# Second biases of the experts moved into their loop, biases and base rows moved in the queues, twelve unread products before the first rows

### Which function is being tuned?

```python
# third part, end of it
h = jax.nn.leaky_relu(norm2 @ W1 + b1, negative_slope=LEAKY_ALPHA)
ff = h @ W2 + b2                      # b2 is f2b in the kernel
norm3 = layer_norm(ff + norm2, gamma, beta)
...
# fourth part
gate_scores = jax.nn.softmax(x @ Wg + bg, axis=-1)
topk_scores, topk_idx = jax.lax.top_k(gate_scores, TOP_K)
...
for e in range(NUM_EXPERTS):
    h = jax.nn.gelu(x @ W1[e] + b1[e])
    y = h @ W2[e] + b2[e]             # b2 is e2b in the kernel
    output = output + y * combine_w[..., e:e + 1]
```

### Which lines change?

- The second biases are read into `stage_in` early, for all partitions. Per tile VectorE takes the bias of the tile's expert times the row weights, then adds the two halves of the product: three operations for two. The products, their transposes and the additions to `res` are gone.
- The base rows are stored as soon as a group is normed. SyncE no longer waits for the stored rows ahead of `stage_end`; GpSimd does, ahead of the last expert's weights.
- In the last batch GpSimd issues `load_low(11, 17)` ahead of the two `add_bias`; further low parts are spread between the roots.
- TensorE makes twelve products of 128x512 that nobody reads, after the sorting products. The first rows are transposed ahead of the wait for the low parts. ScalarE runs one unread Gelu after the last negation.

```diff
@@ sync
+            sp.wait_ge(su_tern, 2)
+            vec(stage_in[:].rearrange("p a n -> p (a n)"), e2b.rearrange("e d -> (e d)"), in_b2)
...
+            def store_base(b, g):
+                sp.wait_ge(d_n4, GB * b + g + 1)
+                t = TB * b + G * g
+                sp.dma_start(sum_tiles[:, t:t + G, :], res[:, t:t + G, :]).then_inc(base_stored, 16)
+
             for b in range(B):
                 for g in range(GB):
                     store_split(b, g)
-            sp.wait_ge(d_stored, 16 * GB * B)
+                for g in range(GB):
+                    store_base(b, g)
             stage_end(sp, END_3)
             sp.wait_ge(r_combine, 1)
             sp.dma_start(split_rows[:, D:RW].rearrange("(t p) n -> p t n", p=P), combine[:]
                          ).then_inc(gates_stored, 16)
-            for n in range(NT // 4):
-                sp.wait_ge(r_b2_in, n + 1)
-                sp.dma_start(sum_tiles[:, 4 * n:4 * n + 4, :], res[:, 4 * n:4 * n + 4, :]).then_inc(base_stored, 16)
@@ gpsimd, last batch
-                        d_rsqrt(y, 0, 1)
-                        add_bias(y, 0)
-                        d_rsqrt(y, 1, 1)
-                        add_bias(y, 1)
-                        load_low(11, EARLY * EBLK)
+                        for g in range(GB):
+                            d_rsqrt(y, g, 1)
+                        load_low(11, 17)
+                        for g in range(GB):
+                            add_bias(y, g)
+                        d_rsqrt(y, 0, 2)
+                        load_low(17, EARLY * EBLK)
+                        d_rsqrt(y, 1, 2)
+                        load_low(EARLY * EBLK, EARLY * EBLK + 2)
...
-            load_low(EARLY * EBLK, EARLY * EBLK + LATE)
+            load_low(EARLY * EBLK + 2, EARLY * EBLK + LATE)
...
+            pool.wait_ge(d_stored, 16 * GB * B)
             load_high(E - 1)
             load_low((E - 1) * EBLK, E * EBLK)
@@ scalar
-            act.wait_ge(r_cT_psum, 1)
-            for n in range(NT // 4):
-                last = act.activation(combineT[:, 4 * n:4 * n + 4, :].rearrange("e t p -> e (t p)"),
-                                      ps[0:E, 4 + n, :], ACT.Copy)
-            last.then_inc(r_cT, 1)
             negate((E - 1) * EBLK, E * EBLK)
+
+            act.activation(unread[:], zero_col[:], ACT.Gelu_apprx_tanh)
@@ vector
             def take_y(j, stored):
 
                 u = j[1] % U
-                dve.wait_ge(m_y_psum, j[0] + 1)
+                e = dve.value_load(tile_expert[0:1, bass.ds(j[0], 1)], min_val=0, max_val=E - 1)
...
-                dve.tensor_scalar(rows_out[:, u, :], y[:, 0:D], w, None, ALU.mult)
-                dve.drain()
-                dve.scalar_tensor_tensor(rows_out[:, u, :], y[:, D:2 * D], w, rows_out[:, u, :], ALU.mult, ALU.add
-                                         ).then_inc(m_y, 1)
+                dve.tensor_scalar(rows_out[:, u, :], second_bias[:, bass.ds(e, 1), :].rearrange("p o d -> p (o d)"),
+                                  w, None, ALU.mult)
+                dve.drain()
+                dve.wait_ge(m_y_psum, j[0] + 1)
+                for part in range(2):
+                    last = dve.scalar_tensor_tensor(rows_out[:, u, :], y[:, part * D:(part + 1) * D], w,
+                                                    rows_out[:, u, :], ALU.mult, ALU.add)
+                    if part == 0:
+                        dve.drain()
+                last.then_inc(m_y, 1)
...
-            for n in range(NT // 4):
-                dve.wait_ge(r_b2, n + 1)
-                for h in range(2):
-                    t = 4 * n + 2 * h
-                    r = res[:, t:t + 2, :].rearrange("p j d -> p (j d)")
-                    last = dve.tensor_tensor(r, bank(B2_BANKS[n] + h), r, ALU.add)
-                last.then_inc(r_b2_in, 1)
@@ tensor
-            pe.wait_ge(r_combine, 1)
-            for t in range(NT):
-                last = pe.transpose(ps[0:E, 4 + t // 4, (t % 4) * P:(t % 4 + 1) * P], combine[:, t, :], ident[:])
-            last.then_inc(r_cT_psum, 1)
-            pe.wait_ge(r_cT, 1)
...
-            second_biases(2)
-            pe.wait_ge(r_b2_in, 1)
-            second_biases(3)
+
+            pe.wait_ge(r_expert, 1)
+            pe.wait_ge(high_in[0], 16 * EBLK * len(HIGH_SETS[0]))
+            for k in range(12):
+                pe.matmul(bank(3), ident16[:], expert_w1(ORDER[0], 0)[:, 0, 0:512], start=True, stop=True)
...
             pe.wait_ge(r_expert, 1)
-            pe.wait_ge(r_b2_in, 4)
-            pe.wait_ge(low_in, 16 * EBLK * E)
             tile_in((0, 0), 0)
             tile_in((1, 1), 0)
+            pe.wait_ge(low_in, 16 * EBLK * E)
```

More of the change, by code:

```diff
@@ L110, in gated_blocks_kernel @@
         bg_s = keep("bg_s", [P, E])
-        e2b_s = keep("e2b_s", [E, D])
         zero_col = keep("zero_col", [P, 1])
@@ L199, in gated_blocks_kernel @@
         w2_s = stage_in[:]
+        second_bias = stage_in[:].rearrange("p a n -> p (a n)").rearrange("p (e d) -> p e d", e=E)
         hT = hT_v.rearrange("p (g c n) -> p g c n", g=NG, c=DC)
@@ L287, in gated_blocks_kernel @@
         combine = sb5("combine", [P, NT, E])
-        combineT = sb5("combineT", [E, NT, P])
+        unread = sb5("unread", [P, 1])
         strictly_lower = sb5("strictly_lower", [P, P])
@@ L333, in gated_blocks_kernel @@
         in_vec, in_vec2, in_late = sem("in_vec"), sem("in_vec2"), sem("in_late")
+        in_b2 = sem("in_b2")
         HIGH_SETS = ((0, 1), (2, 3), (4,), (5, 6), (7,))
@@ L373, in gated_blocks_kernel @@
                              "r_code", "r_expert"))
-        r_shift, r_combine, r_cT_psum, r_cT, r_b2, r_b2_in = (sem(n) for n in (
-            "r_shift", "r_combine", "r_cT_psum", "r_cT", "r_b2", "r_b2_in"))
+        r_shift, r_combine = sem("r_shift"), sem("r_combine")
         r_packed = sem("r_packed")
@@ L470, in rows4 @@
             return ap.unsqueeze(1).to_broadcast([P, G, ap.shape[-1]])
-        B2_BANKS = (4, 6, 0, 4)
         LATE = (E - 1 - EARLY) * EBLK
@@ L533, in _ @@
                 mat(dst[:], src, in_late)
-            sp.dma_start(e2b_s[:], e2b).then_inc(in_late, 16)
             for dst, src in ((f2b_s, f2b), (gamma_s, gamma), (beta_s, beta), (bg_s, bg)):
@@ L724, in _ @@
                             add_bias(y, g)
-                    for g in range(GB):
-                        d_rsqrt(y, g, 2)
                     if not last_turn:
+                        for g in range(GB):
+                            d_rsqrt(y, g, 2)
                         load_low(0, 4)
@@ L778, in _ @@
                 gather(j, j % U)
-            pool.wait_ge(base_stored, 16 * (NT // 4))
+            pool.wait_ge(base_stored, 16 * GB * B)
             scatter(0, 0, None)
@@ L1368, in _ @@
             a_inverses(TB + G, G)
-            dve.wait_ge(in_late, 16 * 8)
+            dve.wait_ge(in_late, 16 * 7)
             def c_attended(b, i):
@@ L1709, in take_y @@
                 y, w = bank(1 + 6 * (j[1] % 2)), row_weight[:, j[1] % WR:j[1] % WR + 1]
-                dve.tensor_scalar(rows_out[:, u, :], y[:, 0:D], w, None, ALU.mult)
+                dve.tensor_scalar(rows_out[:, u, :], second_bias[:, bass.ds(e, 1), :].rearrange("p o d -> p (o d)"),
+                                  w, None, ALU.mult)
                 dve.drain()
-                dve.scalar_tensor_tensor(rows_out[:, u, :], y[:, D:2 * D], w, rows_out[:, u, :], ALU.mult, ALU.add
-                                         ).then_inc(m_y, 1)
+                dve.wait_ge(m_y_psum, j[0] + 1)
[5 more added lines that the diff above has]
+                last.then_inc(m_y, 1)
+            dve.wait_ge(in_b2, 16)
             for j in range(U):
@@ L1991, in _ @@
             second_layer(TB - 1)
-            pe.wait_ge(in_late, 16 * 8)
+            pe.wait_ge(in_late, 16 * 7)
             def c_queries(b, g):
```

### What did one profiled run look like?

How to read it: one execution, slowest core, us unless ns; L and a number is a source line. 1 busy time by engine, 2 the same in 40 slices (tenths; PEclk the granted TensorE clock), 3 DMA queues, 4 the chain that set the end, 5 groups by cost and what they waited for, 6 DMA issues and landing times.

```text
span 718.9 us, 13701 instructions
## 1 busy us (share of the span) xinstructions
PE 563.7 (78%) x4135; PEld 399.1 (56%) x4136; DVE 451.2 (63%) x1194; ACT 309.9 (43%) x645; POOL 263.5 (37%) x275
## 2 busy tenths in 40 slices
PE   4867784698599688998847145789999999999990
PEld 3755143253366455575625143577777777877760
DVE  4698599644676398268696838636555656555550
ACT  2666685275743233335544413034434343434330
POOL 2252533110310146006357273214544454565421
PEclk9879557588799979999859555589999999999996
DMA  8600800000000029806987889802232322222324
GB/s 269 219 1 1 117 1 0 1 0 1 0 1 1 0 33 195 125 1 64 155 120 100 89 136 118 190 17 47 46 46 45 44 44 44 44 44 44 44 31 131
DMA packets 48019, 46.99 MB, mean 65 GB/s; under 512 B 6022, under 2 KB 42090, under 8 KB 47947
## 3 DMA queue, kind: packets, MB, share of 16 engines
q0 software_dynamic: 33216, 31.36, 32.5%
q1 hardware_dynamic: 14763, 15.12, 6.7%
HBM read 49.66 MB, written 11.47 MB: 85 GB/s over the span
## 4 chain that ended last, share of the span: by engine, by line
PE 56%; DVE 20%; ACT 7%; issue 4%; DVEq 4%; DMA 3%; POOL 2%; ACTq 1%; SPq 0%; POOLq 0%
PE ps L2236 15%; PE ps L1770 13%; PE ps L2244 9%; PE ps L2246 5%; PE ps L2021 3%; DVE stats L1172 2%; DVE EWS L1324 2%; PE ps L1957 2%; DVE EWS L1326 2%; DVE EWS L1315 1%; POOL EWS L608 1%; DVE acc L1412 1%; PE ps L2220 1%; DMA split_rows<-EWS 1%; PE ps L1953 1%
## 5 line engine op out<-in xcount | busy, mean ns | idle before, releaser
L2236 PE MATMUL ps<-xT,EWS 128*128 128x128 bf16 x1872 | 159.2, 223 | 5.6 <-DVE xT L1681 4.3
L2236 PEld LDWEIGHTS ps<-xT,EWS 128*128 x1872 | 132.5, 99 | 43.1 <-issue 8.0
L1151 ACT ACTIVATE hid<-ps,expert_b 128x128 f32<-128x128 f32 x312 | 84.6, 382 | 109.7 <-PE ps L2236 109.6
L2244 PE MATMUL ps<-EWS,hid 128*128 x312 | 118.5, 382 | 2.0 <-DVE hid L1700 1.6
L772 POOL DMA_INDIRECT sum_rows<-rows_out,dst_now x39 | 69.9, 1794 | 113.6 <-DVE src_now L1691 79.8
L2246 PE MATMUL ps<-EWS,hid 128*128 x312 | 85.5, 274 | 0.0
L1681 DVE COPY xT<-ps 128x512 bf16<-128x512 bf16 x39 | 16.5, 423 | 78.3 <-PE ps L2220 78.3
L594 POOL TENSOR_SCALAR rstd<-moments 128x4 f32<-128x4 f32 x28 | 11.6, 413 | 119.3 <-DVEq L1176 119.0
L763 POOL DMA_INDIRECT rows_in<-split_rows,src_now x39 | 41.3, 1058 | 33.2 <-DVE src_now L1691 22.6
L1700 DVE TENSOR_TENSOR hid<-hid 128x1024 bf16<-128x1024 f32 x39 | 48.0, 1230 | 3.9 <-issue 1.4
L649 POOL TENSOR_SCALAR EWS<-EWS 128x1024 bf16<-128x1024 f32 x16 | 17.5, 1095 | 83.6 <-ACT EWS L939 75.9
(11 more groups left out here) (275 smaller groups left out, 1120.6 us busy)
## 6 DMA issues: line engine op xcount, KB each, us to landing
EWS<-in_L_ffn_W_dram POOLq DMA_DIRECT2D x64, 256.0 KB, 9.1
res<-in_x_dram SPq DMA_DIRECT2D x4, 512.0 KB, 7.9
res<-EWS POOLq DMA_DIRECT2D x4, 512.0 KB, 9.7
acc<-f2b_s POOLq DMA_DIRECT2D x4, 512.0 KB, 8.0
split_rows<-EWS SPq DMA_DIRECT2D x4, 512.0 KB, 9.0
sum_rows<-res SPq DMA_DIRECT2D x4, 512.0 KB, 4.4
EWS<-in_L_ffn_w_dram SPq DMA_DIRECT2D x1, 1024.0 KB, 9.1
stage_in<-in_L_ffn_w_dram SPq DMA_DIRECT2D x1, 1024.0 KB, 11.2
```

What stands on the lines that cost most here:

```text
L1151: last = act.activation(hid[:, v, m * P:(m + 1) * P], bank(2 + 2 * v + m // 4)[:, (m % 4) * P:(m % 4 + 1) * P], ACT.Gelu_apprx_tanh, bias= ...
L2236: last = pe.matmul(dst, lhsT, rhs, start=(n == 0), stop=(n == len(terms) - 1))
L2244: pe.matmul(at, hid16[:, v, 0, m, :], expert_w2_at(EWS, e, m, 2, DC, H, D), start=(m == 0), stop=False)
```

### How fast was the old version?

| | us |
|---|---|
| median of 3 runs | 718.22 |
| the profiled execution's own time | 720.6 |
| its span | 718.9 |
| TensorE busy | 563.7 |
| VectorE busy | 451.2 |
| GpSimd busy | 263.5 |
| end of the last addition of second biases (line 1728) | 462.40 |
| TensorE's second-bias products (line 2193), busy | 13.3 |
| TensorE busy from 520 to 680 us, granted clock 1.00 throughout | 155.55 |

### What happened to the run time?

The edit cost 0.97% of the run time.

| | before | after |
|---|---|---|
| time, us | 718.66, median of 4 (714.3 to 720.2) | 724.97, median of 4 (724.51 to 725.59) |
| ratio after to before | | 1.0097 [1.0066, 1.0128] |
| span of the profiled execution | 718.9 | 723.0 |
| TensorE busy | 563.7 | 549.9 |
| VectorE busy | 451.2 | 464.5 |

A forecast was written before the change was run, and what follows sets the result against it. One chain of waits was taken to set the end up to the experts' loop, and TensorE inside it. Terms of +6.5 - 2.5 - 1.3 - 2.5 us summed to about 0: likeliest time 718.5 us, range 709 to 727.

The forecast's parts named there:

- The bias behind the low parts: Ahead of the routing: six low-part transfers go first in GpSimd's queue, so the first feed-forward bias lands at 398 us.
- The cost at the last logits: Ahead of the routing: the late bias and TensorE idle, then at half clock, make the logits about 11 us later.
- The wait for the stored rows: Between VectorE's last logits and the next stage: this wait goes, winning 4.7 us.
- Behind the start of the routing: Second biases' products and additions no longer precede the first rows, which must still be gathered: 2.5 us won.
- The first tiles: Start of the experts' loop: early activation table gives 1.3 us, faster products through TensorE's clock 2.5 us.
- The unread products: TensorE's first 48 expert products may take 3.3 us instead of 5.3, next ones stay fast: 0 to 4, taken as 2.5.
- the activation table: Behind the start of the routing: loading it early gives 1.3 us.
- The third operation in the loop: VectorE's extra product per tile in the experts' loop, 0.48 us a tile, hides behind TensorE.
- The sum: Whole kernel: +6.5 - 2.5 - 1.3 - 2.5 = about 0, likeliest time 718.5 us.
- a bias later than 401 us: Ahead of the routing: first bias landing later than 401 us, kernel takes 724 us; no chance of its own given.
- The strongest way to the other side: Bias passes the low parts or lands by 386 us, stage ends 4.5 us earlier, kernel 707 us; no own chance given.

### Why the range held, and which terms were off

The main cause of the measured outcome is the order in GpSimd's transfer queue. Six low-part transfers stood ahead of the feed-forward bias, which was issued 26.4 us behind the first root of the last batch's feed-forward part instead of 18.1, landed 16.4 us after its issue instead of 5.5, and let VectorE stand idle 15.8 us. With this order alone put into the kernel before, it took 733.65 us against 718.22, ratio 1.0218 [1.017, 1.0266]; with the biases put first again in the changed kernel, it took 709.91 instead of 724.97. All else in the change together made the kernel faster by about 8 us.

- **The bias behind the low parts.** I read from landing times that grow with each transfer that the queue works in order, and put the first bias at 398 us in the time of the kernel before. It came at 399.9 so counted (397.4 in a run that was 2.5 us ahead). Right in kind. The cost at the last logits was said to be 11 us. It was 14.5 in the profiled execution of the changed kernel and 12.2 to 12.5 in the four other kernels with this order, so the term was mis-sized by 1.2 to 3.5 us: the landing was 0.7 to 2 us later than forecast, and in the changed kernel's profile TensorE ran the second group's layer at half clock to its end (6.6 us where 3.7 are enough), in the others only in part (5.4 to 5.7 us). The Trainium skill says, in "DMA: Bandwidth & Descriptors", under "Two DMAs through the same engine are not ordered", that descriptors within one queue of one transfer engine start in order. The trace agrees as far as it goes: the six transfers ahead landed from 382.6 to 394.8 us and the bias at 397.45, 16.4 us after its issue; with none ahead it took 5.5 and 6.3.
- **The wait for the stored rows.** Forecast to give 4.7 us. The distance from the last logits to the routing fell from 4.67 to 0.25 us, and putting the wait back cost 4.7. Right.
- **Behind the start of the routing.** The first products start 2.9 us sooner (forecast 2.5). The first tiles were forecast to give another 3.8 us, of which 2.5 by the clock; all that came up to the last tile's rows is 5.3 us, the 2.9 among them, so 2.4. The unread products gave nothing: without them the last tile's rows were ready 0.6 us sooner, not later. TensorE waited 2.9 us for gathered rows behind them and the clock had fallen to 0.50 again. What is left of the 2.4 us fits the activation table, which took 1.28 us ahead of the first Gelu and is now loaded earlier; that was not tried by itself.
- **The third operation in the loop.** I said that it hides behind TensorE. It does for the products, at 0.38 us a tile where 0.48 was said, and not for the end. In the changed kernel nearly every scatter is issued while VectorE subtracts two operands in SBUF, and takes 2.4 us where 1.6 was usual; scatters wait for one another, one by one, so the last was issued 5.2 us after its rows were ready instead of 2.9. With two operations per tile (the biases left out) that gap was 2.8 us and the kernel took 720.58 us. This term was put at nothing: 2.3 us by the gap, 1.3 to 4.4 by the ways in which the runs can be compared.
- **The sum.** In the two traces, +10.1 us up to the routing (forecast 6.5) and -3.5 behind it (forecast -6.3) make 6.6 us where about 0 was forecast; the range of 709 to 727 held 724.97, with the likeliest time, 718.5, 6.5 us too low. Both parts missed by some 3 us to the slow side. That the range held, by 2 us, is owed to its width of 18 us and not to the sum. The prediction gave 724 us for a bias later than 401 us; that time came with the bias at 399.9, by way of the other terms.

The strongest way to the other side, a bias in time and 707 us, is what the changed kernel with the biases put first again shows, 709.91 us.

Left open: how much of the shares is the chance of one execution. Each trace is a single one, and two kernels with the same order in the queue differ by up to 2.3 us at the last logits. The sign and the rank of the terms rest on the medians: 15 us for the order, 4.7 for the wait, 4.4 for the third operation together with its register load and the place of its wait, which were not tried one by one.

### What carries over to other kernels?

In a transfer queue that works in order, a small transfer that an engine waits for goes ahead of the bulk that is needed later; read its time to landing beside that of the transfers ahead of it before moving it, and add the time by which its issue moves. An operation that hides behind the busiest engine can still move the phase in which two other engines meet, so look at the issue times of transfers in the loop and at the end of the chain. Products to warm TensorE up gave nothing here, where a wait of 2.9 us followed them; look at what comes right behind such products.

### What did the runs show of the hardware?

- GpSimd's issue of an indirect transfer and a VectorE subtraction with both inputs in SBUF do not overlap freely. With the subtraction begun 0.05 to 0.85 us earlier, the issue ended about 1.45 us after the subtraction (1.8 to 2.6 us in all); with the subtraction begun at the same moment or later, the issue took 1.59 us. It holds in one direction only: a subtraction begun 0.07 to 0.20 us behind the issue took 1.22 or 1.23 us, as without one. The Trainium skill states, in "SBUF — State Buffer", under "Who interferes with whom", that a VectorE instruction with two SBUF inputs contends with a GpSimd instruction that reads SBUF, and that the order of issue decides who blocks. These rows agree for the issue begun second. The same section infers that such a subtraction does not hold up GpSimd while it writes a transfer's descriptors; for these indirect transfers the measured issue times, 1.8 to 2.6 us instead of 1.59, speak against it.
- Six accumulating transfers of 256 KB in one queue held back a transfer of 512 KB issued 4 us after the first of them to 16.4 us; with none ahead it took 5.5 to 6.3 us, also with such transfers right behind it. The six landed 1.9 to 3.9 us apart.
- TensorE's granted clock rose to 1.00 within the 4 us of the unread products and was 0.50 again when the next work came, after 2.9 us without any. In these stretches it was 0.95 (465 to 468 us) and 0.50 (468 to 474 us).
